# Moving weight folds of the last layer behind the last attention head of a four-layer graph network

### What is the reference?

```python
h = jnp.maximum(_layernorm(x), 0.0)
# layer 0: attention, 8 heads of 32, softmax over masked leaky scores, elu
x = x + elu(attention(h, adj))
# layer 1
h = jnp.maximum(_layernorm(x), 0.0)
agg = mask @ h / jnp.maximum(deg, 1.0)
out = concat([h @ W_self + b_self, agg @ W_nb + b_nb]) @ W_comb + b_comb
x = x + relu(out)
# layer 2: the same with the first 64 neighbours of each row, W_line and W_nb
...
# layer 3, five steps on state = h
for _ in range(5):
    a_in  = A   @ (state @ in_W.T  + in_b)
    a_out = A.T @ (state @ out_W.T + out_b)
    r = sigmoid([a_in, a_out, state] @ r_W.T + r_b)
    z = sigmoid([a_in, a_out, state] @ z_W.T + z_b)
    h_hat = tanh([a_in, a_out, r * state] @ h_W.T + h_b)
    state = (1 - z) * state + z * h_hat
x = x + tanh(state @ o1_W.T + o1_b) @ o2_W.T + o2_b
```

### Which lines change?

The weights of the two f32 products and of the folds are loaded in two parts over the features of heads that are done (`STGA` over heads 0 to 3 and `STGB` over heads 4 to 6). The two products are made within head seven, after its fifth mask, and evicted before the head sums. All three folds stand on TensorE between the bias product behind the last head and layer one's sums; their evictions on ACT and DVE stand behind layer one's norm. The sums change their order, since the folds hold banks 0 to 3, and the transposes of layer one's rows wait for the folds. The weights' places in SBUF are dealt out anew.

```diff
-        W1S, W1Q, W2S, W2Q = (weight(n) for n in range(7, 11))
-        STG1_O = FT_O + 4 * T * FTW * 2
-        STG1 = at(STG1_O, 6 * K * D, F32).rearrange("p (m k d) -> p m k d", m=6, k=K)
-        assert STG1_O + 6 * K * D * 4 <= FT_O + 7 * T * FTW * 2
+        W1S, W1Q, W2S, W2Q = (weight(n) for n in range(1, 5))
+
+        STGA = at(FT_O, 8 * K * D, F32).rearrange("p (m k d) -> p m k d", m=8, k=K)
+        STGB = at(FT_O + 4 * T * FTW * 2, 6 * K * D, F32).rearrange("p (m k d) -> p m k d", m=6, k=K)
+        assert 8 * K * D * 4 <= 4 * T * FTW * 2 and 6 * K * D * 4 <= 3 * T * FTW * 2
...
-        STG3 = at(DQ_O, 6 * K * D, F32).rearrange("p (m k d) -> p m k d", m=6, k=K)
-        WQG = [weight(n) for n in range(3)]
-        WSG = [weight(n) for n in range(3, 6)]
-        WO1, WO2 = weight(6), weight(7)
+        STG3 = at(DQ_O, 5 * K * D, F32).rearrange("p (m k d) -> p m k d", m=5, k=K)
+        WQG = [weight(n) for n in range(5, 8)]
+        WSG = [weight(n) for n in range(8, 11)]
+        WO1, WO2 = weight(0), weight(1)
...
+                if h == 6:
+                    sp.wait_ge(m_used, 4 * T)
+                    sp.wait_ge(base_mm, BASE_AT[3])
+                    for n, name in enumerate(("l1_ws_t", "l1_wn_t", "l1_wc1", "l1_wc2")):
+                        sp.dma_start(STGA[:, n], mat(w[name])).then_inc(w1_in, 16)
+                    for n, name in enumerate(("l3_in_w", "l3_out_w", "l3_r_t0", "l3_r_t1")):
+                        sp.dma_start(STGA[:, 4 + n], mat(w[name])).then_inc(wf_in, 16)
+                    sp.dma_start(b_col[:, 0:K], w["l3_in_b_c"]).then_inc(wf_in, 16)
+                    sp.dma_start(b_col[:, 3 * K:4 * K], w["l3_out_b_c"]).then_inc(wf_in, 16)
 
             sp.wait_ge(m_used, 7 * T)
             sp.wait_ge(base_mm, BASE_AT[H - 1])
-            for n, name in enumerate(("l1_ws_t", "l1_wn_t", "l1_wc1", "l1_wc2", "l2_wl_t", "l2_wn_t")):
-                sp.dma_start(STG1[:, n], mat(w[name])).then_inc(w1_in, 16)
+            for n, name in enumerate(("l3_z_t0", "l3_z_t1", "l3_h_t0", "l3_h_t1")):
+                sp.dma_start(STGB[:, n], mat(w[name])).then_inc(wf_in, 16)
+            for n, name in enumerate(("l2_wl_t", "l2_wn_t")):
+                sp.dma_start(STGB[:, 4 + n], mat(w[name])).then_inc(w2_in, 16)
 
             sp.wait_ge(m_used, H * T)
             sp.wait_ge(x_heads, H + 1)
-            sp.wait_ge(b1_mm, 1)
-            for n, name in enumerate(("l3_r_t2", "l3_z_t2", "l3_h_t2", "l3_o1_t", "l3_in_w", "l3_out_w")):
-                sp.dma_start(STG3[:, n], mat(w[name])).then_inc(w3_in[0], 16)
-            for n, name in enumerate(("l3_in_b", "l3_out_b", "l3_rb", "l3_zb", "l3_hb", "l3_o1b")):
-                sp.dma_start(b_col[:, (n + 2) * K if n > 1 else n * K:(n + 3) * K if n > 1 else (n + 1) * K],
-                             w[name + "_c"]).then_inc(w3_in[0], 16)
+            for n, name in enumerate(("l3_r_t2", "l3_z_t2", "l3_h_t2", "l3_o1_t", "l3_o2_t")):
+                sp.dma_start(STG3[:, n], mat(w[name])).then_inc(w3_in, 16)
+            for n, name in enumerate(("l3_rb", "l3_zb", "l3_hb", "l3_o1b")):
+                sp.dma_start(b_col[:, (4 + n) * K:(5 + n) * K], w[name + "_c"]).then_inc(w3_in, 16)
+
             def turn(L):
...
+            sp.wait_ge(v_mm, 3)
             turn(1)
             sp.wait_ge(b1_hi, 1)
             sp.wait_ge(b1_lo, 2)
             sp.dma_start(b_row[0:1, 0:D], w["l2_bl"].rearrange("(a n) -> a n", a=1)).then_inc(row_in, 16)
-            sp.wait_ge(w3_hi, 4)
-            sp.wait_ge(w3_lo, 4)
-            for n, name in enumerate(("l3_r_t0", "l3_r_t1", "l3_z_t0", "l3_z_t1")):
-                sp.dma_start(STG3[:, n], mat(w[name])).then_inc(w3_in[1], 16)
-            sp.wait_ge(v_mm, 2)
-            for n, name in enumerate(("l3_h_t0", "l3_h_t1", "l3_o2_t")):
-                sp.dma_start(STG3[:, n], mat(w[name])).then_inc(w3_in[2], 16)
             turn(2)
...
-        SUMS = (2, 3, 4, 5, 0, 1, 6, 7)
+        SUMS = {1: (4, 5, 6, 7, 0, 1, 2, 3), 2: (2, 3, 4, 5, 6, 0, 1, 7), 3: (2, 3, 4, 5, 6, 0, 1, 7)}
 
         def first_sums(adj, L, mm_sem):
 
             for q in range(NG):
                 wait_layer(nc.tensor, L, "h_hi", 4 * q + 4)
                 wait_layer(nc.tensor, L, "h_lo", 4 * q + 4)
-                for n in SUMS[:4]:
+                for n in SUMS[L][:4]:
                     sum_part(adj, n, 4 * q, 4 * q + 4, mm_sem)
-            for n in SUMS[4:]:
+            for n in SUMS[L][4:]:
                 if n == 0 and L > 1:
                     nc.tensor.wait_ge(d_v[L - 1], T)
                     nc.tensor.wait_ge(d_sf[L - 1], T)
-                if n == 1 and L == 1:
+                if n < 3 and L == 1:
+
+                    nc.tensor.wait_ge(w3_lo, n + 1)
+                if n == 3 and L == 1:
                     nc.tensor.wait_ge(b1_lo, 1)
-                if n == 6 and L == 1:
-                    nc.tensor.wait_ge(wc_lo, 4)
+                    nc.tensor.wait_ge(v_hi, 1)
                 sum_part(adj, n, 0, T, mm_sem)
...
+            def combined_tensor():
+                pe.wait_ge(w1_in, 16 * 4)
+                pe.wait_ge(base_cp, BASE_AT[H - 1])
+                for m in range(2):
+                    for dk in range(K):
+                        for k in range(K):
+                            mm = t_.matmul(PS[:, 6 + m, dk * D:(dk + 1) * D], STGA[:, m, k, dk * P:(dk + 1) * P],
+                                           STGA[:, 2 + m, k, :], start=(k == 0), stop=(k == K - 1))
+                    mm.then_inc(wc_mm, 1)
+
             for h in range(H):
                 pe.wait_ge(ft_lo, h + 1)
                 bases = BASES[h]
@@ -641,47 +659,45 @@
                         if t == T - 1 and i == FIRST - 1:
                             mm.then_inc(acc_a, 1)
                     mm.then_inc(m_used, 1)
+                    if h == H - 1 and t == 4:
+                        combined_tensor()
                     if t >= 2 and t % 2 == 0 and (t - 2) // 2 < len(bases) - 1:
                         n = (t - 2) // 2
                         base_tensor(BASE_AT[h] + n, *bases[n])
                 for n in range(max(0, len(bases) - 1), len(bases)):
                     base_tensor(BASE_AT[h] + n, *bases[n])
 
-            pe.wait_ge(w1_in, 16 * 6)
-            pe.wait_ge(base_cp, BASE_AT[H - 1])
-            for m in range(2):
-                for dk in range(K):
-                    for k in range(K):
-                        mm = t_.matmul(PS[:, 6 + m, dk * D:(dk + 1) * D], STG1[:, m, k, dk * P:(dk + 1) * P],
-                                       STG1[:, 2 + m, k, :], start=(k == 0), stop=(k == K - 1))
-                mm.then_inc(wc_mm, 1)
             pe.wait_ge(t_sum, 3 * H)
             pe.wait_ge(b1_in, 16 * 2)
             for m in range(2):
                 for k in range(K):
-                    mm = t_.matmul(PS[0:1, 1, 0:D], b_col[:, (m + 1) * K + k:(m + 1) * K + k + 1],
-                                   STG1[:, 2 + m, k, :], start=(m == k == 0), stop=(m == 1 and k == K - 1))
-            mm.then_inc(b1_mm, 1)
-
-            def fold_gate(g, bank, slot):
-
+                    t_.matmul(PS[0:1, 3, 0:D], b_col[:, (m + 1) * K + k:(m + 1) * K + k + 1],
+                              STGA[:, 2 + m, k, :], start=(m == k == 0), stop=(m == 1 and k == K - 1))
+
+            def fold_gate(g, parts):
 
                 for dk in range(K):
                     n = 0
                     for m in range(2):
                         for k in range(K):
-                            mm = t_.matmul(PS[:, bank, dk * D:(dk + 1) * D], STG3[:, 4 + m, k, dk * P:(dk + 1) * P],
-                                           STG3[:, slot + m, k, :], start=(n == 0), stop=(n == 3))
+                            t_.matmul(PS[:, g, dk * D:(dk + 1) * D], STGA[:, 4 + m, k, dk * P:(dk + 1) * P],
+                                      parts[:, m, k, :], start=(n == 0), stop=(n == 3))
                             n += 1
                 for k2 in range(K):
                     n = 0
                     for m in range(2):
                         for k in range(K):
-                            mm = t_.matmul(PS[:, 6, g * K + k2:g * K + k2 + 1],
-                                           STG3[:, slot + m, k, k2 * P:(k2 + 1) * P],
-                                           b_col[:, m * K + k:m * K + k + 1], start=(n == 0), stop=(n == 3))
+                            mm = t_.matmul(PS[:, 3, D + g * K + k2:D + g * K + k2 + 1],
+                                           parts[:, m, k, k2 * P:(k2 + 1) * P],
+                                           b_col[:, 3 * m * K + k:3 * m * K + k + 1], start=(n == 0), stop=(n == 3))
                             n += 1
                 mm.then_inc(v_mm, 1)
+
+            pe.wait_ge(wf_in, 16 * 10)
+            fold_gate(0, STGA[:, 6:8])
+            fold_gate(1, STGB[:, 0:2])
+            fold_gate(2, STGB[:, 2:4])
+            pe.wait_ge(wc_lo, 2)
 
             for L in (1, 2):
```

(91 more changed lines are left out.)

### What did one profiled run look like?

How to read it: one execution, slowest core, us unless ns; L and a number is a source line. 1 busy time by engine, 2 the same in 40 slices (tenths; PEclk the granted TensorE clock), 3 DMA queues, 4 the chain that set the end, 5 groups by cost and what they waited for, 6 DMA issues and landing times.

```text
span 1116.9 us, 17499 instructions
## 1 busy us (share of the span) xinstructions
PE 1037.9 (93%) x7333; PEld 600.6 (54%) x7333; DVE 657.1 (59%) x1151; ACT 471.4 (42%) x644; POOL 57.9 (5%) x83
## 2 busy tenths in 40 slices
PE   3879988989699999979999999999999999999988
PEld 2528988889534854644444444444444444444435
DVE  5598999999951361492278216841585147702784
ACT  5558688999561161253134013411332123302333
POOL 4022110000000000350000000000000000000000
PEclk9999999999989999999999999999999999999999
DMA  8910101101250040017001100110012001200002
GB/s 151 131 42 2 40 39 54 63 39 42 62 125 1 29 74 8 1 34 193 1 10 29 39 1 1 38 38 1 1 32 45 1 1 20 43 15 1 1 0 77
DMA packets 80920, 42.51 MB, mean 38 GB/s; under 512 B 63941, under 2 KB 77769, under 8 KB 79817
## 3 DMA queue, kind: packets, MB, share of 16 engines
q1 hardware_dynamic: 77768, 37.19, 12.8%
q0 software_dynamic: 2304, 4.20, 3.8%
q10 hardware_dynamic: 768, 0.00, 0.0%
HBM read 35.01 MB, written 4.26 MB: 35 GB/s over the span
## 4 chain that ended last, share of the span: by engine, by line
PE 76%; DVE 10%; issue 2%; ACT 1%; DVEq 0%
PE ps L495 34%; PE ps L726 14%; PE ps L722 14%; PE ps L540 5%; PE ps L638 3%; DVE arena L1200 3%; PE ps L624 3%; DVE arena L1186 2%; DVE arena L1129 2%; PE ps L673 1%; PE ps L803 1%; DVE arena L1170 1%; DVE arena L1176 0%; PE ps L544 0%; PE ps L680 0%
## 5 line engine op out<-in xcount | busy, mean ns | idle before, releaser
L495 PE MATMUL ps<-arena 128*128 128x512 fp8e4 x1792 | 390.9, 380 | 13.6 <-DVE arena L441 13.6
L495 PEld LDWEIGHTS ps<-arena 128*128 128x128 f16 x1792 | 175.7, 98 | 226.9 <-ACT arena L462 14.3
L532 DVE SCALAR_TENSOR_TENSOR arena<-ps,arena 128x512 f16<-128x512 f32 x56 | 38.5, 691 | 263.3 <-ACT arena L526 263.2
L882 ACT ACTIVATE arena<-arena 128x2048 fp8e4<-128x2048 f32 x96 | 183.4, 1988 | 3.0 <-PE ps L638 3.0
L722 PE MATMUL ps<-arena 128*128 128x512 f16 x720 | 175.0, 379 | 0.0
L726 PE MATMUL ps<-arena 128*128 128x512 f16 x720 | 175.0, 379 | 0.0
L526 ACT ACTIVATE arena<-ps 128x512 f16<-128x512 f32 x56 | 33.0, 595 | 268.8 <-PE ps L495 268.8
L638 PE MATMUL ps<-arena 128*128 128x132 f16 x2048 | 127.9, 222 | 18.4 <-DVE arena L1129 11.6
L638 PEld LDWEIGHTS ps<-arena 128*128 128x128 fp8e4 x2048 | 120.3, 98 | 22.7 <-DVE arena L1200 8.9
L1367 DVE SCALAR_TENSOR_TENSOR ps<-degb,vcol,ps 128x512 f32<-128x512 f16 x120 | 89.0, 752 | 60.5 <-PE ps L726 60.3
L726 PEld LDWEIGHTS ps<-arena 128*128 128x128 f16 x720 | 70.5, 98 | 84.9
(11 more groups left out here) (136 smaller groups left out, 787.1 us busy)
## 6 DMA issues: line engine op xcount, KB each, us to landing
arena<-source_scores SPq DMA_DIRECT2D x8, 1024.0 KB, 4.7
arena<-in_adj_t POOLq DMA_DIRECT2D x16, 256.0 KB, 20.4
arena<-in_x SPq DMA_DIRECT2D x2, 1024.0 KB, 7.5
residual<-arena SPq DMA_DIRECT2D x1, 2048.0 KB, 7.7
arena<-residual SPq DMA_DIRECT2D x1, 2048.0 KB, 8.2
out<-arena SPq DMA_DIRECT2D x8, 256.0 KB, 2.1
arena<-arena SPq DMA_TRANSPOSE x112, 2.5
arena<-in_l_r_t SPq DMA_DIRECT2D x3, 256.0 KB, 2.8
```

The source lines that it names most:

```text
L495: mm = nc.tensor.matmul(PS[:, n, :], HN[:, t, s, k * P:(k + 1) * P], adj[:, t, c * CH:(c + 1) * CH], start=(t == 0 and s == 0), stop=(t == ...
L532: nc.vector.scalar_tensor_tensor(QT[:, 1, k, c * CH:(c + 1) * CH], PS[:, n, :], 1.0 / ST, QT[:, 0, k, c * CH:(c + 1) * CH], ALU.mult, ALU. ...
L882: a_.activation(MS[:, n % NM, :], SBC[h % 2], ACT.Relu, scale=BIG, bias=BIGS[:, h, t:t + 1], saturate=False).then_inc(y_act, 1)
```

### How fast was the old version?

| what | value |
|---|---|
| time, median of three runs | 1116.69 us (1115.75 to 1121.87) |
| the profiled execution, its own time | 1118.71 us |
| its span in the trace | 1116.9 us |
| TensorE busy / DVE busy / ACT busy | 1037.9 / 657.1 / 471.4 us |
| share of TensorE in the chain that ended last | 76% |
| granted TensorE clock, 250 to 291 us (last heads) | 1.00 |
| the same, 291 to 310 us (behind the last head) | 0.84, TensorE busy 7.79 of 19.00 us |
| the same, 310 to 316.5 us (first sums of layer one) | 0.69 |
| the same, 316.5 to 323.5 us | 1.00 |
| the two f32 weight products behind the last head (from 292.81 us) | 3.67 us |
| rows of layer two, 460.6 to 495 us | TensorE busy 26.51, DVE busy 30.63 of 34.40 us |

### What happened to the run time?

New time over old: 0.9927, so faster.

| | before | after |
|---|---|---|
| time, median of 8 runs of each | 1118.72 us (1115.16 to 1122.61) | 1112.05 us (1109.11 to 1115.03) |
| the profiled execution: its time, its span | 1118.71, 1116.9 us | 1111.55, 1109.8 us |
| TensorE busy / DVE busy / ACT busy | 1037.9 / 657.1 / 471.4 us | 1039.0 / 657.3 / 471.1 us |
| granted clock, 291 to 310 us | 0.84 | 0.91, TensorE busy 15.24 us |
| granted clock, 310 to 316.5 us | 0.69 | 1.00 |

The recorded ratio to the kernel before is 0.9927 with a 95% interval of 0.9906 to 0.9948: faster by 0.73% (the two medians, divided, give 0.9940, which lies in the interval). Eight runs of the kernel before also give a higher median than the three that were known at first (1116.69 us). They fall into two groups, four from 1115.16 to 1116.92 us and four from 1120.51 to 1122.61 us, and the median lies between the groups.

What follows compares the result with a forecast made beforehand. Bound by the vector engine's chain (head sums, residual, norm) from the last mask product, then by TensorE with the folds. Layer one -5.7, layer two -3.6 and about -0.7, together -10.0 us: 1106.7 us, range 1103.5 to 1110.5.

Steps and rivals of the forecast that it cites:

- The folds leave the chain: TensorE's chain after layer one's and two's sums: three folds, 15.4 us, move out; exposed eviction costs 1.5 us per layer.
- The warm start of the sums: Layer one's 256 sums: with TensorE busy up to them the clock stays up, giving back 2.3 us of 57.58 us.
- The products within head seven: Head seven, TensorE nearly full: the weight products make the last mask products and the chain behind come 1.1 us later.
- The start of the sums: Layer one: bias product ends near 299.6, folds near 315.0, so the sums start 5.4 us later than 309.57.
- The rows of layer two: Layer two's rows, paced by the vector engine: one fold eviction of 0.69 us less, about -0.7 us.
- The strongest other side: Before the bias product: 4 us idle lowers the clock, folds at half speed, about 15 us longer, gain gone: 1121 us.

### Where the prediction was right, and the step of it that failed

The kernel became faster by 0.73%, and the main cause is this: on TensorE's chain between the sums and the rows of layers one and two a fold costs its full length, less the eviction of the last sum that it covers there. Three folds of the same size, added there to the changed kernel, made it 12.22 us longer in the trace, and the medians are 12.2 us apart (1112.05 and 1124.23 us). Behind the last head the real three cost less than half of that: with the two f32 weight products left in their old place they made the sums of layer one start 4.7 us later (37.98 us after the start of head seven's mask products, where the kernel before had 33.26), as most of their length fills a hole in which TensorE had stood idle for 10.95 us while DVE and ACT normed the first rows. The products were moved into head seven as well, and that was a loss: it made the sums start another 2.9 us later (40.86 us).

Step by step:

- **The folds leave the chain: right.** The prediction took 15.4 us for three folds and gave 1.5 us back in each of two layers for the eviction that they had covered, 12.4 us in all. The three added folds measured 12.2 us, and in the changed kernel the trace shows a wait of 1.50 us in front of both layers' rows.
- **The warm start of the sums: right.** The 256 sums of layer one took 57.58 us before and 55.29 us after, 2.3 us less as forecast. In the trace before, the granted clock was 0.69 from 310 to 316.5 us, behind 10.95 us of idle time; after the change it was 1.00. The Trainium skill ("TensorE: Matmul & The Clock Gate", section on what's actually happening) says that the array runs at 1.2 GHz after idle time and at 2.4 GHz once it has been busy for a while; the trace agrees.
- **The products within head seven: right in size.** The forecast was that the last mask product comes 1.1 us later; it was 1.24 us (first head sum 17.53 us after the start of head seven's mask products instead of 16.29). With the products put back behind the last head it was 16.29 us again.
- **The start of the sums: the step that failed.** Forecast was 5.4 us later than before, measured 7.6 us. The term that was too small is the bias product and the folds behind it: the prediction let the bias product take its old 1.89 us and put the lowered clock at nothing in its sum, though it named it as the way to a loss. The clock did fall, for a short time: with the products gone from behind the head, TensorE idled 3.76 us before the bias product, which then took 3.13 us, and the first fold 4.12 us. The granted clock was 0.67 from 296 to 298 us, 0.50 from 298 to 300 us and 0.98 from 300 to 302 us. With that idle time filled with 16 matmuls that nobody reads the clock stayed at 1.00, the bias product took 1.89 us, and the sums started 1.64 us earlier. With the products put back there they started 2.88 us earlier, the same 1.64 us for the clock and 1.24 us for head seven. Of the remaining 0.6 us, 0.4 us is the three folds themselves, which took 15.8 us from the bias product's end to the sums (298.09 to 313.90 us in the chain of the kernel with the filler) where 15.4 us were reckoned, and 0.14 us is head seven.
- **The rows of layer two: over-sized.** The prediction gave 0.7 us for one fold eviction less on DVE, because DVE paces these rows. It does: before the change it idled 6.02 and 0.93 us ahead of its first two instructions there, and the trace shows no idle time of it from then on until the sums of layer three resume. But the stage shrank by only 0.22 us (41.82 to 41.60). With three folds added on TensorE and no eviction with them it was 41.60 us again, so 0.22 us is what the eviction was worth and the fold on TensorE changed nothing in these rows. The rows below the list show where the rest went: the eviction (L1056) pushed DVE back by 0.6 us, and the leaky step of the row behind it (L1323, after the change L1327) took 0.41 us, where it took 0.79 us without the eviction. Why it was shorter stays open. Two evictions left the rows of layer one, and there the time from the rows to layer two's sums is 22.86 us in both kernels, so those two counted for nothing, and the prediction had put nothing for them.
- **The strongest other side, that the folds run at half speed for their whole length, did not come.** It would have cost about 15 us; the lowered clock cost 1.64 us. The clock was back at 0.98 in the stretch from 300 to 302 us, with TensorE busy throughout from 298 us on.

DVE before the change, in the rows of layer two:

```profile
469.19 0.68 DVE L1056 SCALAR_TENSOR_TENSOR arena<-ps,arena 128x512 f16<-128x512 f32 x1
469.78 0.48 DVE L1312 SCALAR_TENSOR_TENSOR arena<-ps,deg,b_row 128x256 f32<-128x256 f32 x1
470.17 0.41 DVE L1323 SCALAR_TENSOR_TENSOR arena<-arena 128x256 f32<-128x256 f32 x1
```

The same rows after it:

```profile
460.63 0.47 DVE L1316 SCALAR_TENSOR_TENSOR arena<-ps,deg,b_row 128x256 f32<-128x256 f32 x1
461.02 0.79 DVE L1327 SCALAR_TENSOR_TENSOR arena<-arena 128x256 f32<-128x256 f32 x1
```

Busy times by stretch of the changed kernel, with the granted clock in the third column from the end:

```profile
291.00:310.00 19.00, 15.24 (x96) 11.88 (x93) 16.82 (x55) 7.97 (x17) 0.00 (x0) 0.91 0.24 69
310.00:316.50 6.50, 6.50 (x41) 5.50 (x41) 4.31 (x17) 6.31 (x16) 0.00 (x0) 1.00 0.01 3
```

A clock of 0.91 over 19 us gives away (1 - 0.91) x 19 = 1.7 us of full speed, nearly all of it under the bias product and the first fold: the 1.64 us of the two runs.

Beside the steps, the level was off: the prediction took 10.0 us from 1116.7 us, the median of three runs; the median of eight was 1118.72 us. Measured against it, the medians differ by 6.7 us, and the ratio of 0.9927 is 8.2 us with an interval from 5.8 to 10.5 us. In the traces the stages that the change touches gained 7.0 us. The range of 1103.5 to 1110.5 us stands for a gain of 6.2 to 13.2 us from 1116.7 us, and all three measures of the gain lie inside that; with the kernel before at 1116.7 us the time would have been in the range. So the time of 1112.05 us lies above 1110.5 us by two errors of which either alone would have left it inside: the level, 2.0 us too low, and the 3.0 us by which the gain in the trace fell short: 2.2 us in the start of the sums, 0.2 us from there to layer one's rows, 0.1 us to layer two's rows and 0.5 us in those rows.

### What carries over to other kernels?

Work moved from the chain into a hole is worth what the hole still holds, so measure the hole again with everything else that was moved. If the same change takes work out of an idle stretch (here 3.67 us of products), the stretch grows, and on TensorE a few idle microseconds may be paid twice: here once as 3.76 us of idle time and once as 1.64 us at the lower clock behind it. Work that seems to cost nothing in such a stretch may be what keeps the clock up: put back, it made the sums start 2.88 us earlier, 1.64 us of it by the clock. And a stage that looks roomy because it is bound by another engine has to be counted: head seven took in 3.67 us of products and ended 1.24 us later, so it had some 2.4 us of room.

### What did the runs show of the hardware?

The clock fell at different times after the same kind of idle time. With no matmul from 298.6 us on, it stood at 0.93 in the stretch from 302 to 304 us before the change; with none from 292.4 us on, it was 0.67 from 296 to 298 us after it; with none from 296.65 us on, it was 0.54 from 300 to 302 us in the kernel with three more folds. The three stretches end at nearly the same distance behind the last matmul (5.4, 5.6 and 5.35 us), and the clock had been low for a seventh, two thirds and nine tenths of them. So it did not begin to fall at a fixed time after the last matmul.

An idle time of the same length did not always lower it. Where layer three's sums resume, TensorE had waited 2.38 to 2.40 us in all five traces (before, after, and the three experiments). The 224 sums behind it took 50.19 us in the changed kernel and with the products put back, and 48.51 us in the other three. The changed kernel just there, busy times by stretch with the granted clock in the third column from the end:

```profile
490.00:493.50 3.50, 1.14 (x6) 0.30 (x4) 3.43 (x13) 1.12 (x4) 0.39 (x1) 1.00 0.34 69
493.50:496.00 2.50, 2.47 (x9) 1.06 (x10) 1.27 (x5) 2.44 (x6) 0.00 (x0) 0.73 0.35 72
496.00:498.00 2.00, 2.00 (x7) 0.65 (x5) 0.96 (x3) 1.94 (x5) 0.00 (x0) 0.50 0.86 84
498.00:500.00 2.00, 2.00 (x11) 0.93 (x10) 0.85 (x2) 1.90 (x6) 0.00 (x0) 0.98 0.55 111
```

In the same way the clock dipped in the first heads at different times: 0.92 and 0.96 from 60 to 120 us in the trace before, 0.94 from 120 to 180 us in the one after. Runs of one kernel differ by up to 7.5 us here (1115.38 to 1122.92 us in 13 runs of the kernel before), and the mean granted clock on record for each run goes with the time: the three runs at 0.992 took 1115.38 to 1116.57 us, the ten at 0.983 to 0.988 took 1120.51 to 1122.92 us. Between 0.992 and 0.986 over 1117 us lie 6.7 us of full speed, an estimate that is about the distance between the two groups. In the eight runs of the changed kernel it is the same: 1109.11 us at 0.995, 1115.03 us at 0.989. In which stage the clock was low is known only for the runs with a trace. So two traces should be compared by stages with the clock beside them and not by their ends, and a median of three runs can lie in either group.
